# The skip term of the attention taken from the pair products, x added by VectorE, and epsilon in an extra column

**Profile.** The page is one execution under the profiler, slowest core; times in us unless marked ns, Lnnn a source line. Parts: engine busy times, 40 slices in busy tenths (PEclk is TensorE's granted clock), DMA queues, the critical chain, the costliest instruction groups (busy, mean ns, idle before and its releaser), DMA issues.

```text
span 200.7 us, 3805 instructions
## 1 busy us (share of the span) xinstructions
PE 179.7 (90%) x914; PEld 106.7 (53%) x914; DVE 167.1 (83%) x368; ACT 154.5 (77%) x329; POOL 150.6 (75%) x150
## 2 busy tenths in 40 slices
PE   1887676899879999999999999999999999999773
PEld 1743422636346565646565656565656565667462
DVE  0078999489999898899889988998989898988972
ACT  4558778489989797888889887979795848498631
POOL 0479978498689898979898989898989696342220
PEclk9999996699999999999999999999999999999998
DMA  5999625000006110431033102410111010000001
GB/s 169 270 411 397 196 78 180 3 26 28 26 28 200 38 54 26 139 101 52 28 106 129 52 26 82 153 52 26 53 29 55 27 52 0 29 0 28 0 30 55
DMA packets 11537, 17.24 MB, mean 86 GB/s; under 512 B 1408, under 2 KB 7936, under 8 KB 11008
## 3 DMA queue, kind: packets, MB, share of 16 engines
q1 hardware_dynamic: 11520, 17.05, 25.8%
HBM read 14.95 MB, written 2.10 MB: 85 GB/s over the span
## 4 chain that ended last, share of the span: by engine, by line
PE 39%; POOL 21%; issue 18%; DVE 7%; ACT 6%; DMA 5%; SPq 2%; POOLq 1%; DVEq 0%; ACTq 0%
POOL kv L350 9%; PE y_a L927 5%; PE y_b L927 5%; DMA w_raw<-in_vw 5%; POOL sum L363 4%; PE o_bank L1037 4%; PE mix_bank L961 3%; PE v_bank L1018 3%; PE g_bank L1018 3%; PE y_a L925 3%; PE y_c L927 3%; POOL x_all L377 3%; POOL rstd L343 3%; DVE bias_rep L793 2%; DVE w_clip L784 2%
## 5 line engine op out<-in xcount | busy, mean ns | idle before, releaser
L350 POOL TENSOR_TENSOR kv<-vT,ct_all 128x1024 f32<-128x1024 f32 x32 | 69.4, 2170 | 1.9 <-ACT vT L485 1.9
L363 POOL TENSOR_TENSOR sum<-prod 128x512 f32<-128x512 f32 x29 | 36.9, 1274 | 12.4 <-DVE prod L645 12.3
L455 ACT ACTIVATE silu_g<-g_bank,scales 128x512 f32<-128x512 f32 x30 | 20.5, 683 | 12.8 <-PE v_bank L1018 12.8
L927 PE MATMUL y_a<-kv,toep 128*128 128x512 f32 x48 | 25.2, 606 | 3.2 <-DVE prod L645 2.3
L343 POOL TENSOR_TENSOR rstd<-ve,minus_half 128x1 f32<-128x1 f32 x32 | 17.7, 552 | 12.3 <-DVE ve L683 11.0
L927 PE MATMUL y_b<-kv,toep 128*128 128x512 f32 x48 | 26.0, 624 | 0.7 <-DVE prod L645 0.7
L719 DVE TENSOR_SCALAR v_bank<-bias_rep,inv_x 128x512 f32<-128x512 f32 x30 | 22.6, 754 | 1.2 <-DVE hid L726 0.2
L726 DVE TENSOR_TENSOR hid<-v_bank,silu_g 128x512 f32<-128x512 f32 x30 | 20.5, 683 | 2.8 <-ACT silu_g L455 2.7
L472 ACT ACTIVATE g_bank<-bias_rep,inv_x 128x512 f32<-128x512 f32 x30 | 20.5, 684 | 0.6 <-ACT silu_g L455 0.2
L731 DVE TENSOR_REDUCE hmax<-hid 128x1 f32<-128x1024 f32 x16 | 19.4, 1210 | 0.0
L1018 PE MATMUL v_bank<-w_t,xqT 128*128 128x512 bf16 x60 | 18.3, 388 | 0.9 <-DVE v_bank L719 0.9
(11 more groups left out here) (130 smaller groups left out, 389.8 us busy)
## 6 DMA issues: line engine op xcount, KB each, us to landing
x_all<-in_x SPq DMA_DIRECT2D x8, 256.0 KB, 3.0
toep<-in_toep SPq DMA_DIRECT2D x16, 128.0 KB, 2.1
ct_all<-in_ct SPq DMA_DIRECT2D x8, 256.0 KB, 3.2
c_all<-in_c SPq DMA_DIRECT2D x8, 256.0 KB, 3.5
xt<-in_xt SPq DMA_DIRECT2D x16, 128.0 KB, 2.2
out<-res SPq DMA_DIRECT2D x16, 128.0 KB, 1.8
w_raw<-in_gw SPq DMA_DIRECT2D x1, 1024.0 KB, 7.3
w_raw<-in_vw SPq DMA_DIRECT2D x1, 1024.0 KB, 9.4
```

Source lines behind the costliest of these rows:

```text
L350: pool.tensor_tensor(o.rearrange("p (i b j) -> p i b j", i=NH, j=NH), vT[:, u, half * P:(half + 1) * P].rearrange("p (b i) -> p i b", i=NH ...
L363: pool.tensor_tensor(sum4[:, u, half * UNIT:(half + 1) * UNIT], src[:, 0:UNIT], src[:, UNIT:], ALU.add).then_inc(sum4_done, 1)
L455: act.activation(silu_g[:, half * UNIT:(half + 1) * UNIT], bank_[:, :], ACT.Silu, scale=scales[:, u, 0:1]).then_inc(silu_done, 1)
L927: pe.matmul(bank_[:, :], toep[:, u, 0:P], k[:, half, cols], start=(half == 0), stop=True).then_inc(y_ready, 1)
```

**Starting point.**

| | before |
|---|---|
| median of 3 runs | 201.95 us (201.75 to 202.99) |
| the profiled execution | 202.5 us, span 200.7 us |
| PE (TensorE matmuls) busy | 179.7 us, 90% |
| DVE (VectorE) busy | 167.1 us, 83% |
| ACT (ScalarE) busy | 154.5 us, 77% |
| POOL (GpSimd) busy | 150.6 us, 75% |
| chain that ended last | PE 39%, POOL 21%, issue 18%, DVE 7%, ACT 6%, DMA 5% |
| moved by DMA | 17.24 MB |

**Computes.**

```python
def xattn(v, k, bias, x1, x2, num_heads):      # v 16x128x256, 8 heads, H = 16
    vr, x1r, x2r = (a.reshape(B, H, 8, L) for a in (v, x1, x2))
    kv = vr[:, :, :, None, :] * x2r[:, :, None, :, :]        # pairs (i, j) for each l
    y = irfft(rfft(kv, n=2 * L) * rfft(k, n=2 * L))[..., :L] # causal convolution along l
    y = y + kv * bias.reshape(H, 8)[None, :, :, None, None]  # skip, a factor for each i
    return jnp.einsum('bhijl,bhil->bhjl', y, x1r).reshape(B, D, L)   # sum over i

def bit_linear(x, w, b):                       # x to 8 bits by row, w to -1, 0, 1
    ...
x = x + xattn(layernorm(x), k, skip, ctx, ctx, 8)
h = layernorm(x)
x = x + bit_linear(silu(bit_linear(h, gate_w, gate_b)) * bit_linear(h, val_w, val_b), out_w, out_b)
```

**Change tried.** The skip term of row j is context_j times the sum over i of v_i * skip_i * context_i, and v_i * context_i is the pair i = j of kv. GpSimd multiplies the pairs i = j of a tile (256 of the 2048 columns, read with a stride) by the skip factors, VectorE sums them over the 8 heads to 32 columns in mix_bank and multiplies the context columns by them (term, now with 128 columns of l on the partitions). TensorE takes term as the first of the slices of each half, in the place of xt, and residual adds the rows of x. The block matrix, the skip matmul, vc, the loads of c, xt and blocks, and the waits for them go. The epsilon of both layer norms is a constant 257th column that is squared with the 256 others, in the place of an addition. The order of the other work is as it was. The diff, without declarations, the trivial call sites and the peeled first steps:

```diff
@@ -142,6 +134,7 @@
         g_bank, v_bank = bank("g_bank"), bank("v_bank")
         z_bank = bank("z_bank")
         mix_bank = bank("mix_bank")
+        skip_sums = mix_bank[:, L:L + HALVES * B].rearrange("p (m b) -> p m b", m=HALVES)
         o_bank = bank("o_bank")
         z16 = z_bank[:, :].bitcast(bf16)
         zi16 = z_bank[:, :].bitcast(i16)
...
@@ -276,18 +265,14 @@
             def load_context(g):
                 cols = bass.ts(g, 2 * L)
                 sp.dma_start(ct_all[:, cols], ct_d[:, cols]).then_inc(inputs_in, 16)
-                sp.dma_start(c_all[:, cols], c_d[:, cols]).then_inc(inputs_in, 16)
             def load_pair(g):
-                sp.wait_ge(inputs_in, 48 * g - 32)
+                sp.wait_ge(inputs_in, 32 * (g - 1))
                 load_x(g).then_inc(inputs_in, 16)
                 load_context(g)
             def load_toep(t, u):
                 sp.dma_start(toep[:, u, :], row(toep_d, t)).then_inc(toep_in[u], 16)
-
-            def load_xt(t, u):
-                sp.dma_start(xt[:, u, :], row(xt_d, t)).then_inc(xt_in[u], 16)
             def store(t, u):
                 sp.wait_ge(res_ready, t + 1)
...
@@ -334,7 +314,8 @@
         @block.gpsimd
         def _(pool):
             pool.memset(minus_half[:, :], -0.5)
-            pool.memset(eps[:, :], LN_EPS)
+            pool.memset(xc[:, L:], (L * LN_EPS) ** 0.5)
+            pool.memset(x2c[:, :, L:], L * (L * LN_EPS) ** 0.5)
             pool.memset(ones[:, :], 1.0).then_inc(setup_ready, 1)
             pool.wait_ge(setup_ready, 1)
...
@@ -363,12 +344,24 @@
                 pool.tensor_tensor(sum4[:, u, half * UNIT:(half + 1) * UNIT], src[:, 0:UNIT],
                                    src[:, UNIT:], ALU.add).then_inc(sum4_done, 1)
-            def mask_context(t, u):
-
-                wait(pool, mix_in_psum, t - 1)
-                pool.wait_ge(v_ready, t + 1)
-                pool.tensor_tensor(vc[:, u, :], v[:, u, :], row(c_all, t),
-                                   ALU.mult).then_inc(vc_ready, 1)
+            def own_pairs(u):
+
+                pairs = kv[:, u, :]
+                return bass.AP(pairs.tensor, pairs.offset, [
+                    pairs.ap[0], [PAIRS, HALVES], [NH, B], [B * NH + 1, NH]])
+
+            def skip_pairs(t, u):
+
+                pool.wait_ge(kv_ready, 2 * t + 2)
+                wait(pool, skip_summed, t)
+                if at(t, 0):
+                    pool.wait_ge(skip_in, 16)
+                pool.tensor_tensor(
+                    skipped[:, :, :, :],
+                    own_pairs(u),
+                    skip_rep[:, bass.ts(t, NH)].unsqueeze(1).unsqueeze(1)
+                    .broadcast_to([P, HALVES, B, NH]),
+                    ALU.mult).then_inc(skipped_ready, 1)
             def add_out_bias(t, u):
                 pool.wait_ge(x2_ready, t + 1)
...
@@ -379,14 +372,11 @@
             def rstd1_of(t):
-                pool.wait_ge(square1_ready, t + 1)
-                pool.tensor_tensor(ve1[:, :], var1[:, :], eps[:, :], ALU.add)\
-                    .then_inc(var1_ready, 1)
-                rstd(ve1[:, :], rstd1[:, :], var1_ready, rstd1_ready, t + 1)
+                rstd(var1[:, :], rstd1[:, :], square1_ready, rstd1_ready, t + 1)
             def rstd2_of(t):
-                rstd(ve2[:, :], rstd2[:, :], var2_ready, rstd2_ready, t + 1)
+                rstd(var2[:, :], rstd2[:, :], square2_ready, rstd2_ready, t + 1)
             def step(t, u, g, active):
                 if active(t - 1) and not at(t, 1):
...
@@ -395,15 +385,16 @@
                     add_out_bias(t - 2, u)
                 if active(t + 1):
                     if at(t, -1, 1):
-                        pool.wait_ge(inputs_in, 32 * (t + 3) // 2)
+                        pool.wait_ge(inputs_in, 16 * (t + 3) // 2)
                     kv_half(t + 1, 1 - u, 0)
                     if at(t, -1):
                         rstd1_of(1)
                         kv_half(0, 0, 1)
                         rstd1_of(2)
-                    mask_context(t + 1, 1 - u)
                 if active(t + 1) and active(t):
                     kv_half(t + 1, 1 - u, 1)
+                if active(t + 1):
+                    skip_pairs(t + 1, 1 - u)
                 if active(t - 1):
                     rstd2_of(t - 1)
                 if active(t) and not at(t, 0):
...
@@ -503,40 +494,33 @@
                                accum_out=mean1[:, :]).then_inc(mean1_ready, 1)
                 act.wait_ge(mean1_ready, t + 1)
                 wait(act, v_ready, t)
-                act.activation(xc[:, :], xs[:, :], ACT.Identity, scale=-float(L),
+                act.activation(xc[:, 0:L], xs[:, :], ACT.Identity, scale=-float(L),
                                bias=mean1[:, :]).then_inc(xc_ready, 1)
             def square1(t):
+                if at(t, 0):
+                    act.wait_ge(setup_ready, 1)
                 act.wait_ge(xc_ready, t + 1)
-                wait(act, var1_ready, t)
+                wait(act, rstd1_ready, t)
                 act.activation(squares1[:, :], xc[:, :], ACT.Square, scale=L ** -0.5,
                                accum_out=var1[:, :]).then_inc(square1_ready, 1)
             def normalise1(t, u):
                 act.wait_ge(rstd1_ready, t + 1)
                 wait(act, vT_in_psum, t - 1)
-                wait(act, vc_ready, t - 1)
-                act.activation(v[:, u, :], xc[:, :], ACT.Copy, scale=rstd1[:, :])\
+                act.activation(v[:, u, :], xc[:, 0:L], ACT.Copy, scale=rstd1[:, :])\
                    .then_inc(v_ready, 1)
             def centre2(t, u):
                 act.wait_ge(x2_ready, t + 1)
                 wait(act, xq_ready, t - 1)
-                act.activation(x2c[:, u, :], x2[:, u, :], ACT.Identity, scale=-float(L),
+                act.activation(x2c[:, u, 0:L], x2[:, u, :], ACT.Identity, scale=-float(L),
                                bias=total2[:, :]).then_inc(x2c_ready, 1)
                 act.wait_ge(x2c_ready, t + 1)
-                wait(act, var2_ready, t)
-                act.activation(squares2[:, :], x2c[:, u, :], ACT.Square, scale=L ** -1.5,
+                wait(act, rstd2_ready, t)
+                act.activation(squares2[:, :], x2c[:, u, :], ACT.Square, scale=L ** -0.5,
                                accum_out=var2[:, :]).then_inc(square2_ready, 1)
-
-            def skip_factors(t, u):
-
-                wait(act, mix_in_psum, t - 1)
-                if at(t, 0):
-                    act.wait_ge(consts_in, 16 * 2)
-                act.activation(skipsum[:, u, :], blocks[:, :], ACT.Copy,
-                               scale=skip_all[:, bass.ds(t, 1)]).then_inc(skip_ready, 1)
             def dequant_scales(t, u):
...
@@ -657,35 +639,30 @@
                 dve.tensor_tensor(sum4[:, u, half * UNIT:(half + 1) * UNIT], src[:, 0:UNIT],
                                   src[:, UNIT:], ALU.add).then_inc(sum4_done, 1)
+            def sum_skipped(t):
+                dve.wait_ge(skipped_ready, t + 1)
+                dve.tensor_reduce(skip_sums, skipped[:, :, :, :], AX.X, ALU.add)\
+                    .then_inc(skip_summed, 1)
+
             def skip_term(t):
-                dve.wait_ge(skip_in_psum if at(t, TILES - 1) else mix_in_psum,
-                            1 if at(t, TILES - 1) else t + 1)
-                sums = y_c[:, 0:L] if at(t, TILES - 1) else mix_bank[:, L:2 * L]
-                dve.tensor_tensor(term[:, :], sums, row(c_all, t), ALU.mult)\
-                   .then_inc(term_ready, 1)
+                dve.wait_ge(skip_summed, t + 1)
+                wait(dve, mix_in_psum, t)
+                c = ct_all[:, bass.ts(t, L)].rearrange("p (m b j) -> p m b j", m=HALVES, j=NH)
+                dve.tensor_tensor(term[:, :, :, :], c, skip_sums.unsqueeze(3)
+                                  .broadcast_to([P, HALVES, B, NH]), ALU.mult)\
+                    .then_inc(term_ready, 1)
             def residual(t, u):
                 dve.wait_ge(mix_in_psum, t + 1)
-                dve.wait_ge(term_ready, t + 1)
                 wait(dve, x2c_ready, t)
                 wait(dve, xb_ready, t - 1)
-                dve.scalar_tensor_tensor(x2[:, u, :], mix_bank[:, 0:L], 1.0, term[:, :],
+                dve.scalar_tensor_tensor(x2[:, u, :], mix_bank[:, 0:L], 1.0, row(x_all, t),
                                          ALU.mult, ALU.add, accum_out=total2[:, :])\
-                   .then_inc(x2_ready, 1)
-
-            def mixed(t, u):
-                skip_term(t)
-                residual(t, u)
-
-            def eps2(t):
-
-                dve.wait_ge(square2_ready, t + 1)
-                dve.tensor_scalar(ve2[:, :], var2[:, :], LN_EPS, float(L * L), ALU.add, ALU.mult)\
-                   .then_inc(var2_ready, 1)
+                    .then_inc(x2_ready, 1)
             def max_x(t, u):
                 dve.wait_ge(x2c_ready, t + 1)
-                dve.tensor_reduce(xmax[:, :], x2c[:, u, :], AX.X, ALU.max,
```

(98 more changed lines are left out.)

4 lines of the change are left out of this document (removed).

**Outcome.** The kernel now needs 1.3% more time.

The changed kernel takes 205.12 us (median of 4 runs, 204.41 to 205.75), the kernel before on the same chip 201.85 us (201.50 to 202.99). The ratio is 1.0134 with a 95% interval of 1.0095 to 1.0173: it is slower by 1.3%, where 198.0 us had been forecast. Some executions of one kernel come out 1 to 1.5% slower than the rest, at a lower granted clock; the ratios leave these out, and each compares a kernel with the kernel before on the same chip.

The account below looks back on a forecast made before the run. The prediction took TensorE to bound the middle of the kernel, with VectorE and GpSimd close behind. Gains of 1.9 us (90 to 167 us), 0.8 (46 to 90), 1.0 (start) and 0.3 (drain) summed to 4.0: 198.0 us, range 195.6 to 200.8.

Parts of the forecast that it names:

- The drain: End of the kernel: loses the epsilon step and the skip matmul, 0.3 us less.
- the start: Start of the kernel: 0.33 of some 3.3 MB and one issue go ahead of the second weight load, about 1.0 us.
- The middle of the kernel is bound by TensorE: 90 to 134 us: TensorE busy 43.87 of 44 us, one tile every 10.12 us; without the skip pair about 9.7.
- the 0.25 us a tile: 90 to 167 us: 0.25 of the skip matmul pair's 0.43 us counted for each of 7.6 tiles, 1.9 us.
- of equal size: GpSimd, each tile: swaps its 0.73 us context product for a strided one of equal size; about 9.1 to 9.3 us.
- The reduction: VectorE, each tile: gains a reduction of 256 elements, about 0.42 us like the multiply of that size.
- The way to the other side: VectorE is the limit, 0.3 us more in each of 16 tiles: about 206 us; slower by over 1% 0.07.
- 0.8 us more: 46 to 90 us: residual no longer waits for a multiply, a guess of 0.2 us for each of four tiles.
- the residual freed of its multiply: 46 to 90 us, where TensorE idles 2.25 us: residual no longer waits for a multiply in front, 0.8 us.

**Why the prediction was wrong.**

**The main cause.** The time of a tile was set by a closed loop of GpSimd and VectorE, not by TensorE, and the change made that loop longer. In each tile GpSimd sums the second half of the products, adds the output bias, forms the pair products kv, does one small product, and computes the second norm's rstd; VectorE waits for that rstd, and further on in its order makes the product that GpSimd's next sum waits for. The small product was 0.73 us long in the kernel before (context times v). The new one (own pairs times skip factors) is 0.85 us long, and it reads what kv has just written, so in six tiles of the full pipeline it first waits 0.17 us for it. GpSimd's part of the loop grew from 7.35 to 7.72 us where one such tile is compared with one of the kernel before, and the mean time of the ten tiles from the 4th to the 14th from 10.23 to 10.53 us, which makes 3.0 us. The drain took 0.6 us more and the time outside the profiled span 0.6 us more, and the start gave back an estimated 0.9 us: the medians are 3.3 us apart (201.85 and 205.12 us). With that product alone moved to the end of GpSimd's step, out of the loop, the changed kernel took 199.05 us.

**"The middle of the kernel is bound by TensorE" was the step that failed.** It rested on a TensorE busy for 43.87 of 44 us and a chain of waits that stayed on it. The chain did so only up to 130 us; from there to 172 us it ran through GpSimd's sum, out bias, kv and rstd. Three runs show that the loop set the tile. With the changed kernel's small product kept in its place and made as short as the old one, TensorE was without the skip matmul and a tile still took the 10.23 us of the kernel before: the 0.25 us a tile that the forecast counted for TensorE's lighter work came to nothing. The kernel before with an addition of 0.3 us put in the loop took 205.58 us, 3.0 us more than it took beside it. With the same addition at the end of GpSimd's step it took 202.84 us, against 202.4 for the kernel before beside it. The loop was not far ahead of the next limit, though: with the kernel before's own small product moved out of it, the tile fell only from 10.23 to 10.12 us. TensorE, busy 43.68 of 44 us there, or the second norm's rstd, which then waited for VectorE, stopped it; no run tells which.

**TensorE's busy time was read as work.** For the same matmuls it was 10.20 us a tile in the kernel before (43.87 of 44 us at 10.23) and 10.05 with only GpSimd's small product moved (43.68 of 44 at 10.12); without the skip matmul it was 9.99 in the changed kernel (41.74 of 44 at 10.53) and 9.65 with the new product out of the loop. It stretches with the tile. The Trainium skill, page "Perfetto Trace Analysis", section "Identifying the Most-Contended Engine", says to find the engine with the highest occupancy and to work on that first, but it calls matmul busy time a poor measure for TensorE and asks for the share of peak arithmetic and the busy share of the weight loads instead. This trace agrees with the warning: the weight loads were busy for 26.07 of the same 44 us, 59%, when the matmuls stood at 99.7%.

**GpSimd's idle time was taken for slack.** It was 0.86 us a tile, ahead of the sum of the second half, and ended by VectorE's product. The forecast counted GpSimd at 9.1 to 9.3 us a tile, under TensorE's 9.7. The amount was about right (38.79 of 44 us at 10.53 us a tile is 9.28), but the idle time lay in the loop: VectorE's product came when it did because VectorE could not start that part of its order before GpSimd's rstd. A second sign of it was in the profile before: VectorE's range_x, its first use of that rstd, started within 0.2 us of the end of it, tile after tile.

**The new product was called "of equal size".** It was 0.12 us longer than the old one (0.85 for 0.73), with a stride of 129 elements in its input, and it started 0.17 us after the end of kv in six tiles from 83 to 136 us and 0.08 us after it in the later ones, where the old one started 0.05 us before that end. With a product that reads contiguous data loaded long before, in the same place, the tile was back at 10.23 us and the kernel at 201.92 us. The Trainium skill, page "GPSIMD Engine Reference", section "Performance pitfalls for Q7 kernels", gives about 2.9 cycles an element for 1.9 when a read steps by more than 8 bytes. The trace agrees with the direction, but with this two-input product it shows 16%, not 50%.

**The other sizes of the work were about right.** The reduction took 0.42 us, as forecast, and TensorE without the skip matmul was busy 9.65 us a tile, against 9.7 forecast, once the new product was out of the loop. A tile then took 9.85 us, 0.38 us less than before the change, where the forecast had counted 0.25.

**The way to the other side was the wrong one.** Slower had been allowed for, at about 206 us, through VectorE as the limit with its added reduction. The time is near by luck, the mechanism is not: with the reduction cut from 0.42 to 0.21 us the kernel took 205.47 us, and VectorE only idled longer for the rstd.

**The start gave back less.** The second weight load was to land 1.0 us sooner with 0.33 MB fewer ahead of it, and 0.8 us more were to come between 46 and 90 us; the estimate of what came of both is 0.9 us. The load was issued 0.95 us sooner (at 4.01 us for 4.96), but took 10.1 us instead of 9.4, so ScalarE's sum over it began at 14.14 us instead of 14.38. The sum of the weights was read by VectorE at 18.36 us instead of 16.92: VectorE's first reduction, ahead of it in program order, waited 1.65 us for the first product of own pairs, and an addition behind that took 1.57 us for 0.69. In the profiled executions the start was 2.16 us shorter all the same, but the granted clock differed there: it fell to 0.71 and 0.61 from 30 to 40 us in the kernel before, and to 0.66 from 25 to 30 us only in the changed one. The kernel before with its small product moved, with the clock at 1.00 all through the start, reached the fourth tile's out bias at 67.07 us, sooner than the changed kernel (67.44). How much of the start's gain is the change's and how much the clock's is not settled.

**The drain was to be 0.3 us shorter and was 0.6 us longer.** The forecast put nothing down for a new wait: TensorE's mix of the last tile now needs VectorE's term first, where it had needed rows that were loaded before, and it waited 1.76 us for it. No run takes this wait out.

**The epsilon column and the residual freed of its multiply** were to help the second norm. In the changed kernel rstd2 stood in GpSimd's program order behind the small product and never waited for its input from 60 to 172 us (in one tile the squares end at 114.56 us and rstd2 starts at 115.65), so with the loop as it is an earlier input gives nothing. No run tests them alone.

**What to carry to other kernels.**

When an engine looks full, look for a loop beside it before pricing what is taken off it: follow a wait of each other engine back through the program order of the engine that ends it, and see whether it returns to the first. Follow the chain of waits through all of the stretch that the forecast counts, not through a part of it: here it left TensorE at 130 us. Idle time inside such a loop is no slack; 0.32 us of work put in it cost 0.25 us a tile here, and nothing outside it. An instruction whose result is needed much later belongs behind the one that another engine waits for; here that move alone brought the changed kernel from 205.12 to 199.05 us.

**What the runs showed of the hardware that was not expected.**

The product of own pairs, which waits for the GpSimd instruction just before it (kv, 1024 elements), started 0.17 us after that one's end in six tiles of the changed kernel and 0.08 us after it in others; rstd behind an addition of one element started 0.07 us after it. Without a wait an instruction started some 0.04 us before the recorded end of the one ahead. A product of 256 float32 elements with one input read at a stride of 129 elements took 0.85 us, with both inputs contiguous 0.73 us, and an addition of 64 elements 0.32 us.
